# Two graph attention layers on one core: other first and last steps, and eight scores and exponentials a step early

## The chip, the cores and the metric

The kernel runs on one NeuronCore of a Trainium2 chip. The engines named here are TensorE (PE, matmuls; its weight loads are PEld), VectorE (DVE), ScalarE (ACT), GpSimd (POOL) and SyncE (SP), whose queue starts all DMA transfers of this kernel. The metric is the device time of one launch in microseconds.

## The reference

x is (16, 512, 256) in float32, adj a symmetric 512 x 512 matrix of zeros and ones. Two layers follow one another, each with 8 heads of 32 columns:

```python
h = relu(layernorm(x))
attn = softmax(where(adj == 0, -inf, q @ k.T / sqrt(32)))       # per batch entry and head
o = (attn @ v) @ w_proj + b_proj
x = x + o + layernorm(o) * gamma + beta                          # layer 0
...
h = relu(layernorm(x))
x = x + (softmax(q @ k.T / sqrt(32) + (1 - adj) * -1e9) @ v) @ Wo + bo   # layer 1, q, k, v with bias
```

## The kernel before

**Units and steps.** A unit is one batch entry in one layer; there are 32. The kernel is a pipeline of steps t.c = -3 to 32. In a step, the code of unit t.c + d stands under `t.has(d)`. A step has 8 slots of 4 quarters, written (s, q); each engine runs its own list in that order, and tables such as `QK_AT` say at which place an operation stands. Engines meet only through semaphores. In step c:

- unit c + 3: x is loaded into `x_in`; VectorE takes statistics (`tile_stats`, L649, `tile_moments`), GpSimd makes rstd by a power of -0.5 and the shift (L473 to L495), ScalarE normalises (`centre`, L578).
- unit c + 2: TensorE transposes (L893), ScalarE and VectorE evict a high and a low f16 part (`ht_hi`, `ht_lo`), TensorE projects q and k, 24 matmuls of 512 columns (L908) into the two `work` banks, and ScalarE and VectorE evict high and low parts again (`qk_parts`). SyncE stacks them with three transfers per pair of heads (`stack_pair`, L353).
- unit c + 1: scores by query (L859), one 512-wide matmul for each of 32 (head, tile) places, each followed on VectorE by mask and row maximum in one operation (L667). The maxima of four heads are turned by a matmul (`turn_max`, L928), negated (L676) and placed by DMA as row 97 of the stack (`place_max`, L359). V is projected (L920).
- unit c: scores by key, 32 places. For each a bank among three gets the mask, either copied there by ScalarE (L587, an S in the string `LAID_BY`) or by a matmul with the identity (L848, a T), then the score (L849); ScalarE takes the exponential into `prob` (L611). GpSimd adds the four tiles of a head in two additions (`sum_head`, L484, L488), heads 4 to 7 of the last unit excepted, which VectorE adds (`sum_last`, L789, L793). TensorE multiplies by v into the bank `pv` (L873, f32, four heads side by side): heads 0 to 3 ("even") in step c, the others ("odd") in step c + 1.
- unit c - 1: TensorE sums over partitions (`sum_rows`, L886), VectorE copies the sums out (L332), two transfers fold them to 128 x 32, VectorE takes reciprocals (L682), and they go through HBM and back, spread over partitions (L368 to L375). VectorE multiplies them into the heads (L689), TensorE projects (`project_out`, L936), VectorE adds the residual (L699, layer 1).

**Before the steps.** GpSimd makes constants (`pool_consts`). VectorE splits the q/k/v weights of both layers into high and low f16 parts (`split_weights`, L639, L642) and makes `mask_q`. After step -2 TensorE transposes the mask (L1026), VectorE copies it out (L817), then splits the second layer's weights; three matmuls mark the score banks (L1033); a product of `bias_v` and the second output weights (L1040) is joined to the output bias (L829). Then step -1 begins.

**Step starts.** In the first three and in the last steps TensorE's step begins with `banks_free`, which waits until every use of the work banks in the step before has been evicted.

**After the steps.** Step 32 has only the odd heads of unit 31, its sums and its projection. SyncE then waits for the stores.

## Time and profile before

| | |
|---|---|
| median of 3 runs | 1384.97 us (1384.77 to 1385.15) |
| the profiled execution: time, span | 1386.8 us, 1385.0 us |
| TensorE, ScalarE, GpSimd, VectorE busy | 94%, 83%, 83%, 81% |
| step -1 starts (first score by query) | 34.25 us |
| step 0 starts (first score by key) | 62.93 us |
| last exponential ends | 1351.43 us |

The span is the time from the first to the last instruction of the profiled execution; the execution's own time is 1.8 us more, and the span is within 0.1 us of the median of the runs without a profile. Times in the trace are counted from the span's start. A matmul's record is longer than what it costs when the next one follows at once, so matmuls are costed by the distance of their starts.

### The profile page before, as it was taken

To read this page: it belongs to the slowest core of one execution; us is meant where nothing else is said; L and a number is where in the kernel's file an instruction comes from. 1 tells how busy PE (TensorE), PEld (TensorE's weight loads), DVE (VectorE), ACT (ScalarE), POOL (GpSimd) and SP (SyncE) were. 2 spreads that over 40 slices of the span, in tenths; PEclk is the share of its full clock that TensorE was granted. 3 is DMA by queue.
4 is the path that set the end of the run, shared out by engine and by line. 5 is a ranking of instruction groups with operands and counts; after the bars stand their busy time and mean duration, and the time that the engine had idled before them with its cause. 6 is when DMAs were issued, how large, how long until landed. Compare 5 with 4: busy or idle time off the path is not lost.

```text
span 1385.0 us, 25072 instructions
## 1 busy us (share of the span) xinstructions
PE 1303.2 (94%) x7497; PEld 578.0 (42%) x7497; DVE 1126.1 (81%) x3027; ACT 1154.9 (83%) x2127; POOL 1154.2 (83%) x795
## 2 busy tenths in 40 slices
PE   4899999999999999999999999999999999999983
PEld 2334444444444444444444444444444444444322
DVE  4877889889889889889888988788888888777741
ACT  2398988889888888888899899999999999998840
POOL 4088799999999999999999998888988888888770
PEclk9899999999999999999999999999999999999997
DMA  5322233442333442332343333344333333432111
GB/s 171 87 63 67 67 90 89 108 108 64 89 95 85 103 108 71 89 95 81 100 107 80 94 109 86 97 108 108 83 77 97 100 89 98 108 92 73 38 47 62
DMA packets 103751, 124.06 MB, mean 90 GB/s; under 512 B 19648, under 2 KB 69824, under 8 KB 103616
## 3 DMA queue, kind: packets, MB, share of 16 engines
q1 hardware_dynamic: 103616, 122.46, 33.2%
q8 instruction: 60, 0.98, 0.3%
q14 instruction: 75, 0.61, 0.1%
HBM read 54.00 MB, written 17.30 MB: 51 GB/s over the span
## 4 chain that ended last, share of the span: by engine, by line
PE 78%; DVE 8%; ACT 5%; issue 4%; DMA 3%; POOL 2%; SPq 0%; DVEq 0%; ACTq 0%; POOLq 0%
PE pv L873 16%; PE score_k L849 14%; PE score_q L859 14%; PE work L908 11%; PE work L920 6%; PE score_k L848 5%; PE work L886 4%; PE work L936 4%; DVE unused L667 3%; DVE x_res L721 2%; ACT prob L611 2%; PE work L893 2%; DMA recip<-recip_rows 2%; ACT centred L578 1%; PE work L928 1%
## 5 line engine op out<-in xcount | busy, mean ns | idle before, releaser
L667 DVE CUSTOM_DVE_ANT_0 unused<-score_q,mask_q 128x512 bf16<-128x512 f32 x1024 | 682.6, 685 | 175.8 <-PE score_q L859 172.8
L611 ACT ACTIVATE prob<-score_k 128x512 f32<-128x512 f32 x1024 | 587.6, 591 | 123.6 <-PE score_k L849 120.3
L484 POOL TENSOR_TENSOR half_sum<-prob 128x1024 f32<-128x1024 f32 x252 | 603.4, 2394 | 53.6 <-ACT prob L611 31.0
L488 POOL TENSOR_TENSOR prob_sum<-half_sum 128x512 f32<-128x512 f32 x252 | 336.5, 1335 | 89.1 <-PE work L886 71.7
L849 PE MATMUL score_k<-stack 97*128 97x512 f16 x1024 | 391.0, 382 | 10.6 <-ACT score_k L587 7.1
L859 PE MATMUL score_q<-stack 96*128 96x512 f16 x1024 | 391.4, 383 | 9.4 <-DVE row_max L667 5.7
L587 ACT ACTIVATE score_k<-mask_k 128x512 f32<-128x512 bf16 x590 | 352.3, 601 | 17.7
L873 PE MATMUL pv<-prob,v 128*32 128x512 f32 x2048 | 247.7, 602 | 2.8 <-DVE x_res L699 2.8
L849 PEld LDWEIGHTS score_k<-stack 97*128 97x128 f16 x1024 | 99.6, 97 | 172.4 <-issue 82.8
L848 PE MATMUL score_k<-mask_k,ident_b 128*128 128x512 bf16 x434 | 165.5, 381 | 1.8 <-ACT prob L611 1.7
L859 PEld LDWEIGHTS score_q<-stack 96*128 96x128 f16 x1024 | 100.7, 98 | 131.4 <-DVE row_max L667 43.6
L873 PEld LDWEIGHTS pv<-prob,v 128*32 128x32 f32 x2048 | 54.2, 109 | 134.4 <-issue 126.3
L908 PE MATMUL work<-ht_hi,w_lo 128*128 128x512 f16 x256 | 97.7, 384 | 0.0
L936 PE MATMUL work<-w_o,heads_even 128*128 128x256 f32 x256 | 78.4, 387 | 20.0 <-DVE heads_odd L689 19.3
L667 DVE DVE_READ_ACCUMULATOR2_ANT row_max<- 128x1 f32 x1024 | 83.6, 82 | 0.0
L578 ACT ACTIVATE centred<-x_in,shift,rstd 128x256 f32<-128x256 f32 x128 | 72.2, 595 | 13.3 <-POOL shift L495 12.6
L908 PE MATMUL work<-ht_hi,w_hi 128*128 128x512 f16 x256 | 78.2, 387 | 1.6 <-DVE ht_lo L745 1.4
L936 PE MATMUL work<-w_o,heads_odd 128*128 128x256 f32 x256 | 77.3, 384 | 0.0
L908 PE MATMUL work<-ht_lo,w_hi 128*128 128x512 f16 x256 | 77.3, 383 | 0.0
L848 PEld LDWEIGHTS score_k<-mask_k,ident_b 128*128 128x128 bf16 x434 | 42.1, 97 | 74.1 <-ACT prob L611 32.6
L893 PE MATMUL work<-ident_f,centred 128*128 128x128 f32 x256 | 40.6, 283 | 26.8 <-ACT centred L578 14.5
L936 PEld LDWEIGHTS work<-w_o,heads_even 128*128 128x128 f32 x256 | 49.5, 195 | 38.8 <-DVE heads_odd L689 20.7
(84 smaller groups left out, 1453.8 us busy)
## 6 DMA issues: line engine op xcount, KB each, us to landing
stack<-qk_parts SPq DMA_DIRECT2D x384, 128.0 KB, 2.4
x_in<-x SPq DMA_DIRECT2D x32, 512.0 KB, 6.9
recip<-recip_rows SPq DMA_DIRECT2D x64, 256.0 KB
x_res<-x SPq DMA_DIRECT2D x32, 512.0 KB, 5.4
x<-x_res SPq DMA_DIRECT2D x16, 512.0 KB, 3.3
out<-x_res SPq DMA_DIRECT2D x16, 512.0 KB, 3.2
prob<-w_qkv SPq DMA_DIRECT2D x2, 768.0 KB, 7.8
prob<-adj SPq DMA_DIRECT2D x1, 1024.0 KB, 8.3
```

The costliest lines, as they stand in the source:

```text
L484: pool.tensor_tensor(half_sum[:], prob[:, h, 0:2, :], prob[:, h, 2:4, :], ALU.add).then_inc(half_done, 1)
L488: pool.tensor_tensor(prob_sum[:, h, :], half_sum[:, 0, :], half_sum[:, 1, :], ALU.add).then_inc(sum_done, 1)
L578: last = nc.scalar.activation(centred[:, n, :], x_in[:, n, :], ACT.Identity, bias=shift[:, n:n + 1], scale=rstd[:, n:n + 1])
L587: nc.scalar.activation(score_k[n % K_BANKS][:], mask_k[:, n % TILES, :], ACT.Copy).then_inc(mask_laid, 1)
L611: nc.scalar.activation(prob[:, s, q, :], score_k[(4 * s + q) % K_BANKS][:], ACT.Exp, scale=1.0 / (ROOT * S_SCALE)).then_inc(prob_done, 1)
L667: nc.vector.tensor_tensor_reduce(out=unused[:, q % 2, :], in0=score_q[q % 2][:], in1=mask_q[:, q, :], scale=1.0, scalar=-3.0e38, op0=ALU.a ...
L848: nc.tensor.matmul(bank[:], ident_b[:], mask_k[:, q, :], start=True, stop=False)
L849: nc.tensor.matmul(bank[:], k_stack[t.parity(0)][0:STACK + 1, s, PARTS * q:PARTS * (q + 1)], q_stack[t.parity(0)][0:STACK + 1, s, :], star ...
L859: nc.tensor.matmul(score_q[q % 2][:], q_stack[t.parity(1)][0:STACK, s, PARTS * q:PARTS * (q + 1)], k_stack[t.parity(1)][0:STACK, s, :], st ...
L873: last = nc.tensor.matmul(pv[HEAD * j:HEAD * (j + 1), :], v[t.parity(d)][:, k, HEAD * h:HEAD * (h + 1)], prob[:, h, k, :], start=(k == 0), ...
L908: last = nc.tensor.matmul(work[m % 2][:], w[:, k, PARTS * m:PARTS * (m + 1)], ht[:, k, :], start=(n == 0), stop=(n == 5))
L936: last = nc.tensor.matmul(dst, heads_of(t, -1, half)[:, PARTS * n:PARTS * (n + 1)], w_o[t.layer(-1)][:, half, :], start=(half == 0), stop= ...
```

## The change

What goes on at the start:

- GpSimd's identity in f16 goes; two small operations (a product and a power) are issued behind its constants.
- TensorE issues 18 matmuls of 512 columns on the identity before step -2 and 14 more after the mask's transposes, into a `work` bank that nobody reads. The three bank-marking matmuls and their semaphore go.
- In step -2 the q/k projection uses four banks (`qk_bank`), waits for `ht_lo` only at its second part, and the wait for the first weight split moves to its start.
- ScalarE makes the high part of the second layer's weights and copies the masks, at (6, 2) of step -2. VectorE takes the statistics of unit 1 after its part of step -2, then makes the low part.
- The bias product goes to the bank `pv`; its join moves to (1, 0) of step -1.
- In step -1 the even maxima of unit 0 are turned, negated and placed at (4, 1) and (4, 2), not at (6, 2), through `pv` (`max_bank`). SyncE places them ahead of the pairs 0 and 1 of unit 1. Scores 0 to 7 by key, their masks and exponentials stand in the last eight places of step -1; the other 24 are spread over the 32 places of step 0 (`keys_at`).

At the end:

- `banks_free` goes; some waits become finer.
- Head 7 of unit 30 is summed by VectorE in step 31 (`sum_late`). Of unit 31, VectorE makes only the first addition of every head (`halve_last`); matmuls with a block of ones sum the rest over tiles and partitions and leave the sums spread over partitions (`spread_sums`). VectorE takes reciprocals 512 or 256 columns wide from the bank; no transfer is in between.
- The last projection is split by halves into four banks, the odd heads are normalised in two halves straight from `pv`, and the output is stored in two transfers. The residual of unit 31 is loaded and biased in step 31.
- ScalarE lays 11 masks of unit 31, not 3.

```diff
+LAST = UNITS - 1
...
+LAST_HALF_AT = ((2, 1), (2, 2), (3, 0), (3, 3), (4, 3), (5, 3), (6, 3), (7, 3))
+LAST_RECIP_AT = (6, 1)
+LAST_SPREAD_AT = (5, 2)
...
-LAID_BY = ('TSSSTSSSSTSTTSSTTSTSSSTSSTSTTTTT', 'SSSTSSSSSSTTSSTSTSTTSSSTSSTSSSTT', 'SSSTTTTTTTTTTTTTTTTTTTTTTTTTTTTT')
-POOL_CONSTS = 9
+LAID_BY = ('TSSSTSSSSTSTTSSTTSTSSSTSSTSTTTTT', 'SSSTSSSSSSTTSSTSTSTTSSSTSSTSSSTT', 'SSTTSTTSTTSTTSTTSTTSTTSTTSTTSTTT')
+POOL_CONSTS = 8
+BIAS_AT = (1, 0)
+EARLY = 8
+FIRST_MAX_AT, FIRST_NEGATE_AT, FIRST_LAID_AT = (4, 1), (4, 2), (5, 0)
+WARM_EARLY, WARM_LATE = 18, 14
...
+    return t.c == LAST or (t.c == LAST - 1 and h == HEADS - 1)
+def keys_at(t, s, q):
+    i, total = 4 * s + q, 4 * SLOTS
+    if t.c == -1:
+        return [(t.next(), i - total + EARLY)] if i >= total - EARLY else []
+    if t.c == 0:
+        return [(t, n) for n in range(EARLY + i * (total - EARLY) // total, EARLY + (i + 1) * (total - EARLY) // total)]
+    return [(t, i)] if t.has(0) else []
...
+        def qk_bank(t, m):
+            return (score_k + [pv])[m] if t.c == -2 else work[m % 2]
+        def max_bank(t, d):
+            return pv if t.c == -1 else work[0]
...
+        dead = stack[(LAST - 1) % 2][:, :, :, :].rearrange("p a h n -> p (a h n)").bitcast(F32)
+        last_half = [prob_sum[:, :, :].rearrange("p (j i) n -> p j i n", i=2),
+                     dead.rearrange("p (j i n) -> p j i n", j=4, i=2)]
...
+        last_out = (work[1], work[0], score_k[0], score_k[1])
...
+                if t.c == LAST:
+                    load_residual(t, 0)
+                if t.c == -1:
+                    need(sp, neg_max_done, 1)
+                    place_max(t, 1, 0)
...
+            n, dst = LAST % 2, tokens(out, BATCH - 1)
+            for k in range(2):
+                tiles = slice(2 * k, 2 * k + 2)
+                sp.wait_ge(tile_added, 2 * k + 2)
+                sp.dma_start(dst[:, tiles, :], x_res[n][:, tiles, :]).then_inc(stored[n], 16)
+            sp.wait_ge(stored[1 - n], 16 * (UNITS // 2))
+            sp.wait_ge(stored[n], 16 * (UNITS // 2 + 1))
...
+            pool.tensor_tensor(warm[:], eps[:], minus_one[:], ALU.mult).then_inc(warmed, 1)
+            pool.wait_ge(warmed, 1)
+            pool.tensor_tensor(warm[:], eps[:], minus_half[:], ALU.pow).then_inc(warmed, 1)
+            pool.wait_ge(warmed, 2)
...
+                    if s == SLOTS - 1 and t.c == LAST:
+                        bias_residual(t, 0)
...
+            def copy_masks():
+                for n in range(2):
+                    act.wait_ge(mask_turned, n + 1)
+                    nc.scalar.activation(mask_k[:, 2 * n:2 * n + 2, :].rearrange("p t n -> p (t n)"),
+                                         score_q[n][:].bitcast(BF16), ACT.Copy).then_inc(mask_k_done, 1)
...
+                        if t.c == -2 and (s, q) == CENTRE_AT[0]:
+                            act.wait_ge(w_loaded[1], 16)
+                            nc.scalar.activation(w_hi[1][:], w_in[1], ACT.Copy, scale=W_SCALE).then_inc(w_high, 1)
+                            copy_masks()
...
-                        if t.has(0):
-                            need(act, score_k_ready, t.count(32, 0, 4 * s + q + 1))
-                            if q == 0:
...
-                        n = 4 * s + q + K_BANKS
-                        if n < 32 and t.has(0):
-                            lay_mask(t, n)
-                        if (s, q) == (7, 2) and t.has(1):
+                        for u, n in keys_at(t, s, q):
+                            exponential(u, n)
+                        if (s, q) == (7, 2) and t.has(1) and t.c >= 0:
                             lay_mask(t.next(), 0)
-                        if (s, q) == (7, 3) and t.has(1):
+                        if (s, q) == (7, 3) and t.has(1) and t.c >= 0:
                             lay_mask(t.next(), 1)
                             lay_mask(t.next(), 2)
+                        if t.c == -1 and (s, q) == FIRST_LAID_AT:
+                            for n in range(K_BANKS):
+                                lay_mask(t.next(), n)
...
+                need(dve, prob_done, 32 * (LAST - 1) + 4 * h + 4)
+                nc.vector.tensor_tensor(half, prob[:, h, 0:2, :], prob[:, h, 2:4, :], ALU.add).then_inc(late_half_done, 1)
+                need(dve, late_half_done, 1)
+                need(dve, denom_ready, LAST - 1)
+                nc.vector.tensor_tensor(prob_sum[:, h, :], half[:, 0, :], half[:, 1, :], ALU.add).then_inc(late_sum_done, 1)
+            def halve_last(h):
+                need(dve, prob_done, 32 * LAST + 4 * h + 4)
+                need(dve, denom_ready, LAST)
+                nc.vector.tensor_tensor(last_half[h // 4][:, h % 4, :, :], prob[:, h, 0:2, :], prob[:, h, 2:4, :], ALU.add
+                                        ).then_inc(last_half_done, 1)
+            def reciprocals_last(g, columns):
+                need(dve, sums_spread[g], 1)
+                need(dve, heads_done, 2 * LAST - 1 + g)
+                nc.vector.reciprocal(recip[g][:, columns], score_q[g][:, columns]).then_inc(last_recip[g], 1)
...
+            def normalise_last_odd(n, columns):
+                need(dve, last_recip[1], n + 1)
+                need(dve, pv_done, 4 * UNITS)
+                need(dve, proj_ready, 2 * LAST)
+                nc.vector.tensor_tensor(heads_odd[:, columns], pv[:, columns], recip[1][:, columns], ALU.mult
+                                        ).then_inc(heads_done, 1)
+            def add_last(n):
+                need(dve, out_ready, n + 1)
+                need(dve, res_biased, 2 * UNITS)
+                res = x_res[LAST % 2][:, n, :]
+                nc.vector.tensor_tensor(res, last_out[n][:, 0:DIM], res, ALU.add).then_inc(tile_added, 1)
...
+            def last_of(s, q):
+                if (s, q) == (0, 1):
+                    sum_late(HEADS - 1)
+                if (s, q) in LAST_HALF_AT:
+                    halve_last(LAST_HALF_AT.index((s, q)))
+                if (s, q) == LAST_RECIP_AT:
+                    reciprocals_last(0, slice(0, TOKENS))
+            def finish_last():
+                normalise_last_even()
+                for n in range(2):
+                    columns = slice(n * DIM, (n + 1) * DIM)
+                    reciprocals_last(1, columns)
+                    normalise_last_odd(n, columns)
+                for n in range(TILES):
+                    add_last(n)
...
-            for n in range(2):
-                dve.wait_ge(mask_turned, n + 1)
-                nc.vector.tensor_copy(mask_k[:, 2 * n:2 * n + 2, :].rearrange("p t n -> p (t n)"),
-                                      score_q[n][:].bitcast(BF16)).then_inc(mask_k_done, 1)
-            split_weights(1)
-            dve.wait_ge(mask_k_done, 2)
+            dve.wait_ge(x_loaded, 16 * 2)
+            dve.wait_ge(moments_done, 4)
+            for k in range(2):
+                tile_stats(Step(-2), x_in, stats, stats_done, k)
+            dve.wait_ge(shift_done, 1)
+            tile_moments(Step(-2), stats, moments, (stats_done, moments_done), 8)
+            split_low(1)
             dve.wait_ge(consts_loaded, CONSTS)
...
+            def keep_warm(count):
+                wide = ident_b[:, :].unsqueeze(1).to_broadcast([PARTS, TILES, PARTS])
+                for _ in range(count):
+                    nc.tensor.matmul(work[0][:].rearrange("p (t n) -> p t n", t=TILES), ident_b[:], wide, start=True, stop=True)
...
-            def banks_free(t):
-                for semaphore, per, d, extra in ((ht_lo_done, 2, 2, 0), (qk_lo_done, 4, 2, 0),
-                                                 (v_done, 2, 1, 0), (neg_max_done, 2, 0, 1), (proj_done, 2, -1, 0)):
-                    need(pe, semaphore, min(t.count(per, d, extra), per * UNITS))
...
+            def spread_sums(g):
+                need(pe, last_half_done, 4 * g + 4)
+                need(pe, max_done, 32 * UNITS)
+                for i in range(2):
+                    for j in range(4):
+                        last = nc.tensor.matmul(score_q[g][HEAD * j:HEAD * (j + 1), :], ones_f[:, 0:HEAD],
+                                                last_half[g][:, j, i, :], start=(i == 0), stop=(i == 1))
+                last.then_inc(sums_spread[g], 1)
...
+            def project_last(half):
+                for n in range(TILES):
+                    if half == 0 and n == 0:
+                        need(pe, heads_done, 2 * LAST + 1)
+                        need(pe, proj_done, 2 * LAST)
+                        need(pe, prob_done, 32 * UNITS)
+                    if half == 1 and n % 2 == 0:
+                        need(pe, heads_done, 2 * LAST + 2 + n // 2)
+                    heads = heads_odd if half else heads_even[LAST % 2]
+                    last = nc.tensor.matmul(last_out[n][:, 0:DIM], heads[:, PARTS * n:PARTS * (n + 1)], w_o[1][:, half, :],
+                                            start=(half == 0), stop=(half == 1))
+                    if half:
+                        last.then_inc(out_ready, 1)
+            def finish_last(t):
+                times_v(t, -1, 1, 0)
+                spread_sums(1)
+                times_v(t, -1, 1, 1)
+                project_last(0)
+                project_last(1)
...
-                if (t.c < 2 or t.c > UNITS - 4):
-                    banks_free(t)
+                if t.c == UNITS:
+                    finish_last(t)
+                    return
                 for s in range(SLOTS):
                     for q in range(QUARTERS):
-                        if t.has(0):
-                            scores_by_key(t, s, q)
+                        for u, n in keys_at(t, s, q):
+                            scores_by_key(u, n // 4, n % 4)
...
-                            if part == 0:
+                            if t.c == -2:
+                                if m == 0 and part == 0:
+                                    need(pe, w_split, 1)
+                                    need(pe, ht_hi_done, 2)
+                                if m == 0 and part == 1:
+                                    need(pe, ht_lo_done, 2)
+                            elif part == 0:
...
-                        if (s, q) == EVEN_MAX_AT and t.has(1):
+                        if t.c == -1 and (s, q) == FIRST_MAX_AT:
+                            need(pe, bias_joined, 1)
+                            turn_max(t, 1, 0)
+                        if (s, q) == EVEN_MAX_AT and t.has(1) and t.c >= 0:
...
-            pe.wait_ge(w_split, 1)
+            keep_warm(WARM_EARLY)
...
-            pe.wait_ge(mask_k_done, 2)
-            for bank in score_k:
-                last = nc.tensor.matmul(bank[:], ident_b[:], mask_k[:, 0, :], start=True, stop=True)
-            last.then_inc(banks_marked, 1)
-            pe.wait_ge(w_split, 2)
+            turn_masks()
+            keep_warm(WARM_LATE)
...
+            pe.wait_ge(qk_lo_done, 4)
             for h in range(HALVES):
-                last = nc.tensor.matmul(score_q[0][:, 0:DIM], bias_v_cols[:, h, :], w_o[1][:, h, :],
+                last = nc.tensor.matmul(pv[:, 0:DIM], bias_v_cols[:, h, :], w_o[1][:, h, :],
...
-            pe.wait_ge(bias_joined, 1)
+            pe.wait_ge(w_split, 2)
+            pe.wait_ge(mask_k_done, 2)
```

## Rows read from the trace of the kernel before

**Rows 1.** The page: busy time by engine, the clock in 40 slices, one costly group

```profile
PE 1303.2 (94%) x7497; PEld 578.0 (42%) x7497; DVE 1126.1 (81%) x3027; ACT 1154.9 (83%) x2127; POOL 1154.2 (83%) x795
...
PEclk9899999999999999999999999999999999999997
...
L667 DVE CUSTOM_DVE_ANT_0 unused<-score_q,mask_q 128x512 bf16<-128x512 f32 x1024 | 682.6, 685 | 175.8 <-PE score_q L859 172.8
```

**Rows 2.** Stretches: length, busy (count) of PE, PEld, DVE, ACT, POOL; clock; DMA share; GB/s

```profile
14.16:25.83 11.67, 10.25 (x36) 4.77 (x37) 5.14 (x14) 2.98 (x5) 8.48 (x6) 1.00 0.16 48
25.83:34.25 8.42, 3.72 (x23) 2.07 (x20) 5.43 (x10) 2.56 (x5) 0.00 (x0) 0.77 0.61 137
34.25:62.93 28.68, 24.11 (x91) 9.27 (x92) 25.23 (x77) 7.74 (x14) 1.60 (x4) 0.77 0.28 64
62.93:98.60 35.67, 33.25 (x178) 14.25 (x178) 28.13 (x86) 32.10 (x61) 26.92 (x18) 1.00 0.31 69
98.60:1315.77 1217.17, 1189.79 (x6954) 530.66 (x6953) 1033.66 (x2808) 1087.90 (x2003) 1083.57 (x732) 1.00 0.34 90
```

**Rows 3.** Timeline, start: start us, us, engine, line, operation, idle before

```profile
8.20 3.15 POOL L476 TENSOR_TENSOR rstd<-var_eps,minus_half 128x4 f32<-128x4 f32 x1
...
11.95 2.07 ACT L578 ACTIVATE centred<-x_in,shift,rstd 128x256 f32<-128x256 f32 x4 [9.94 <-POOL shift L495]
...
22.33 1.01 POOL L476 TENSOR_TENSOR rstd<-var_eps,minus_half 128x4 f32<-128x4 f32 x1
```

**Rows 4.** Timeline of the first q/k projection and its last eviction

```profile
19.20 1.06 PE L908 MATMUL work<-ht_lo,w_hi 128*128 128x512 f16 x2
...
20.05 1.06 PE L908 MATMUL work<-ht_hi,w_hi 128*128 128x512 f16 x2
...
23.91 0.59 PE L908 MATMUL work<-ht_lo,w_hi 128*128 128x512 f16 x2
...
24.34 0.59 PE L908 MATMUL work<-ht_hi,w_hi 128*128 128x512 f16 x2
...
26.46 0.69 DVE L755 SCALAR_TENSOR_TENSOR qk_parts<-work,qk_parts 128x512 f16<-128x512 f32 x1 [0.60 <-ACT qk_parts L563]
```

**Rows 5.** Timeline between that projection and step -1

```profile
27.07 1.28 DVE L817 COPY mask_k<-score_q 128x1024 bf16<-128x1024 bf16 x2
...
28.27 0.95 DVE L639 TENSOR_SCALAR w_hi<-prob 128x1536 f16<-128x1536 f32 x1
...
29.25 1.76 DVE L642 SCALAR_TENSOR_TENSOR w_lo<-prob,w_hi 128x1536 f16<-128x1536 f32 x1
30.92 0.16 DVE L823 TENSOR_SCALAR bias_qk<-bias_in 128x4 f32<-128x4 f32 x1
...
31.62 2.04 PE L1040 MATMUL score_q<-w_o,bias_v_cols 128*128 128x256 f32 x4 [2.39 <-DVE bias_v_cols L825]
```

**Rows 6.** Timeline of ScalarE in step 31

```profile
1328.37 4.57 ACT L611 ACTIVATE prob<-score_k 128x512 f32<-128x512 f32 x9
```

**Rows 7.** Timeline of steps 31 and 32

```profile
1331.98 2.58 DVE L789 TENSOR_TENSOR x_in<-prob 128x1024 f32<-128x1024 f32 x1 [2.33 <-ACT prob L611]
...
1344.49 1.21 DVE L789 TENSOR_TENSOR x_in<-prob 128x1024 f32<-128x1024 f32 x1
...
1359.61 1.93 PE L886 MATMUL work<-prob_sum,pick 128*32 128x512 f32 x16
...
1364.67 0.35 DVE L682 RECIPROCAL sums<-sums 128x32 f32<-128x32 f32 x1 [2.39 <-DMA sums<-recip]
...
1374.19 0.69 DVE L689 TENSOR_TENSOR heads_odd<-heads_odd,recip 128x512 f32<-128x512 f32 x1 [1.96 <-DMA recip<-recip_rows]
...
1381.31 0.38 SPq L390 DMA_DIRECT2D out<-x_res  x1
```

**Rows 8.** Waits of TensorE, 1200 to 1356: us in total, times, longest

```profile
PE work L936 <- DVE heads_odd L689: 5.9, 1, 5.9
PE score_k L849 <- DVE x_res L699: 3.3, 3, 1.1
```

184 lines of the change are left out of this document (110 added, 74 removed).

## The prediction

> **What bounds the kernel now.** I read the busy shares and the clock line of the page first [rows 1], then the busy time by stretch [rows 2], then the timeline of both ends. The reader is to see in [rows 1] that TensorE is busy 94% of the span, at full clock in all but the ends. [Rows 2] say where the other time is: from 98.6 to 1315.8 us, thirty steps of 1217.17 / 30 = 40.6 us, TensorE has work 1189.8 of 1217.2 us. The change leaves those steps as they are. Outside them are 98.6 us before and 69.2 us after, in which every engine waits. So the forecast is about two chains of single waits, at the start and at the end, and a start that comes earlier moves all that follows by the same amount, since the middle is paced by TensorE and not by a clock time.
>
> **The start before step -1 (34.25 us).** The chain is: load x, statistics, GpSimd's reciprocal root, centring, turning, the first q/k projection, its eviction, then mask copies, the second weight split and the bias sum, all on VectorE.
> - *GpSimd's first use.* The first rstd took 3.15 us, the second 1.01 [rows 3]; the warm operations move the surplus, 2.1 us, into the time in which x is loading. The bounds are 0 (VectorE's weight split, which runs beside the first one, was the cause) and 2.1. I take 2.1: centring starts near 9.8, not 11.95, and lasts 2.07. Turning starts at 11.9.
> - *Clock.* The projection's matmuls start every 0.427 us up to 23.4 and every 0.216 from there (two every 0.85 or 0.43) [rows 4]. The page's granted clock says full speed over all of that; the spacing says 1.2 GHz first. 24 matmuls take 8.3 us; all fast 5.2, all slow 10.2. The 18 warm matmuls start near 2.1 us and, at a mixture of the two spacings, end near 8 to 9.8. Then TensorE is idle for 2 to 4 us before it turns. In [rows 2] an idle stretch costs the clock: 0.77 over 25.83 to 34.25, in which TensorE did 3.7 us of work. So I expect only part of the warmth to survive: projection 6.5 us, between 5.2 and 8.3.
> - *Banks and waits.* Four banks in place of two, and the high terms start without ht_lo: 0.7 us (one VectorE eviction, [rows 4]). Turning 1.9, two evictions of 0.6 partly behind it, then the projection from 14.3 to 20.8 (before: 17.52 to 25.83). qk_lo is done 1.35 later (ScalarE, VectorE), at 22.2; before at 27.15 [rows 4], which is 26.46 + 0.69.
> - *Behind it on VectorE*: statistics and moments of unit 1 are now here (1.9 us), then one weight split of 1.76, then bias_qk and bias_v_cols, 0.56 [rows 5]: 26.4. The mask copies (1.28) and the high split (0.95) have gone to ScalarE, which has nothing else until centring; it ends them by 24.8. TensorE's bias product follows, 2.04 us before [rows 5] and 1.2 if the clock is full; the bias join leaves the front of the step. The 14 warm matmuls take 3.0 us at full clock and lie in the wait for VectorE. Their 6.0 at half clock would reach 27.6, 1.2 past bias_v_cols. SyncE's three stack transfers for pair 0 are issued from 22.2 and land near 26.5, just in time.
> - Step -1 starts at 28.0, not 34.25: **6.2 us** (4 to 9).
>
> **Step -1 (28.7 us before).** VectorE is busy 25.2 of it [rows 2]: it is the bound, and the bias join adds 0.42. A full clock from its start takes about 2 us of VectorE's waits away. But now the last eight slots hold eight scores and exponentials. ScalarE's evictions start 0.51 us apart [rows 6]; in these slots it has 2 for v, 4 centrings, 8 exponentials and 6 masks: 20 x 0.51 = 10.2 us, against 8 x 0.69 = 5.5 of VectorE's maxima [rows 1]. TensorE can leave when the mask for score 7 is laid, some 6.9 us after slot 24 (at 20.5): 27.4 to 28. I take 27.9, **0.8 us** less; 0 to 2 is the range. The even maxima are turned at slot (4, 1), and their copy to the stack stands on SyncE in front of the pairs of unit 1. It waits for a VectorE operation at (4, 2), those pairs for one at (5, 1), so nothing is held up.
>
> **Step 0 (35.67 us before).** ScalarE was busy 32.1 us of it in 61 instructions, TensorE 33.3 [rows 2], and it began with TensorE held by ScalarE. After, 24 scores, 13 masks, 32 scores by query and 24 projections are left: 93 x 0.216 = 20.1 us, and 24 half-wide ones (2.6), transposes (0.9), two halves of pv (3.7, each a little under the sums of the same shape in [rows 7]) and the maxima (0.3): 27.6. ScalarE loses 14 x 0.51 = 7.1 and keeps some 3.5 from the step before: 28.5. With 1.5 us of waits, about what a middle step has, it lasts 30: **5.5 us** less (3 to 7). GpSimd's sums of unit 0 start as soon as head 0 is there, also earlier, and were 26.9 us of this step; they end before step 1 wants them.
>
> Start: 6.2 + 0.8 + 5.5 = **12.5 us** (7 to 17).
>
> **Step starts 29 to 31.** The function that waits for all work banks goes. It stood three times with 1.1 us for the last projection's VectorE operation, 3.3 in all [rows 8]. The waits now stand at the instructions that need them, behind other matmuls. I take **3 us** (1 to 3.3). The first steps show no such wait.
>
> **Step 31 and the end (69.2 us before).** Three things go. In step 31 TensorE stood 5.9 us for heads_odd [rows 8]: VectorE did unit 31's sums beside GpSimd, and the same addition took 2.58 us with GpSimd busy and 1.21 without it [rows 7]. Now GpSimd sums nothing of unit 31, and VectorE does eight first halves of 1.2 us; the reciprocals arrive near 1339, as before, and TensorE comes there near 1341. More masks are laid by ScalarE (11, not 3): ScalarE's pace is 0.51 x 1.34 = 0.68 us a score where TensorE needs 0.37, which costs about 1.2 us between the blocks of f32 matmuls. The spread of the first four heads' sums adds 1.9 us to TensorE. I get the last score at 1345.1 and its exponential by 1346.3.
>
> Then, on the old time axis: first half of pv (1.9) to 1348.2; VectorE, which had a 512-wide reciprocal, two halves and two evictions to do, ends its last half near 1348.5 to 1349; spread (1.93, as [rows 7]) to about 1350.8; second half of pv to 1352.7; even half of the projection 1.75 to 1354.4. Beside it VectorE: reciprocal of 256 columns, product, the same again, then two matmul pairs and the last addition. The price of a wide reciprocal is the open one: the 128x32 took 0.35 us [rows 7]. With 0.06 of it fixed it is 9.0 ns a column, 2.4 us for 256 and 4.7 for 512; with 0.16 fixed (a four-column operation took that, [rows 5]) 5.9 ns and 1.7. I take 2.3. So 1350.8 + 2 x (2.3 + 0.45) = 1356.3, 0.9 of matmuls, 0.5 of addition, 1357.7, and the store with what follows 3.7 [rows 7]: 1361.4. Before: the sums' way through three DMA steps, from 1361.5 to the start of the last product at 1374.2 [rows 7], and the projection behind it. **23.6 us** (18 to 26).
>
> The Trainium skill ("VectorE: DVE Perf Modes", section "First, the fixed hardware budget") says that a reciprocal is an iterative divide with a repeat count of 8. At the page's 0.96 GHz that would be 8.3 ns a column, an estimate of 2.1 us for 256; the sum by it ends 0.4 us earlier. By the row the rule holds about.
>
> The Trainium skill ("GPSIMD Engine Reference", section "Key points") says that GpSimd shares its SBUF interfaces with VectorE and contends with instructions of two SBUF inputs. The 2.58 and 1.21 above agree; by the rule the halves stay at 1.2 us only while GpSimd adds no residual, which it does once for unit 31 near 1339, an estimate of 1 us in the chain above.
>
> **Sum.** 12.5 + 3 + 23.6 = 39.1; the profiled span is 1385.02 and the median 1384.97, the same: 1346.
>
> **Rivals.**
> - *The start is given back by ScalarE and the clock (0.15).* Warm matmuls end too early (clock falls, 24 matmuls take 8.3 us again, step -1 is at 1.2 GHz as before) and ScalarE's 10.2 us in eight slots lengthen step -1 by 2 us. For it: clock 0.77 in both stretches of [rows 2]. Against: 14 more warm matmuls right before the step. The start gives 6 us: 1352.
> - *VectorE becomes the bound of the end (0.12).* Reciprocals at 4.7 and 2.4 us, halves at 2.5 rather than 1.2 when GpSimd adds residuals, the last half 4 us late, the spread behind it: the end gives 18: 1352 to 1354.
> - *Starting earlier gains nothing, because GpSimd paces the first steps (0.05).* It is busy 83% [rows 1]. Against: it starts earlier too and TensorE never stood for it at a step start. 1358.
> - *More than I sum (0.07).* Both step -1 and the projection fully warm, reciprocals at 1.7: 1338.
> - *Slower (0.02).* The middle steps get one more collision of GpSimd and VectorE on the path each, 2.58 against 1.21: 30 x 1.37 = 41 us, 1387. It decides from 39.1 / 30 = 1.3 us a step. Nothing that these steps issue is changed; only addresses are.
> - *My forecast, 1341 to 1351: 0.59.*
>
> **Numbers.** 1346; the range reaches to the second rival's upper end and the fourth's: 1338 to 1355. Within 0.2% (2.8 us) is what this kernel's measurement can tell from no change. Slower by more 0.02, the same 0.02 (all three gains nearly cancelled by the last rival), faster 0.96.
>
> **What would show it.** In the profile after: first rstd near 1 us and centring near 10; q/k projection over before 21.5; step -1's first score by query at 27 to 29; step 1's start at 85 to 88 (old 98.6); no TensorE wait for x_res at step starts; the last exponential's end 15 us before the end of the span; no transfer of sums between them; 128x256 reciprocals of 1.7 to 2.4 us. I am wrong if a middle step is no longer 40.6 us, or if the first warm matmuls hold TensorE past 12 us.

## The result, and the profile after

The changed kernel took 1362.93 us (median of 4 runs, 1360.06 to 1363.74), the kernel before 1385.06 on the same chip: 0.9832 of its time, 95% interval 0.9813 to 0.9851. That is 1.7% less and clear of the noise, but 17 us later than the forecast and outside its range. The profiled execution has a span of 1361.24 us, 23.8 less than before; 39.1 were forecast. It goes into the parts of the prediction's sum like this. A step is counted here from one unit's first score by query to the next one's, so step 0 before runs from 63.36 to 97.65 us and lasts 34.29.

| | before | after | gained | forecast |
|---|---|---|---|---|
| step -1 starts | 34.25 | 31.18 | 3.1 | 6.2 |
| step -1 lasts | 29.11 | 33.82 | -4.7 | 0.8 |
| step 0 lasts | 34.29 | 35.27 | -1.0 | 5.5 |
| steps 1 to 27 | | | -0.5 | 0 |
| step starts 29 to 31 | | | 3.2 | 3 |
| from unit 31's first key score to the end | 69.25 | 45.58 | 23.7 | 23.6 |

The end and the step starts came as forecast. The start, which should have given 12.5 us, took 2.6. Neither of the two things that the prediction had named as its refutation happened: a middle step takes 40.5 us (1215.39 over 30), and the first warm matmuls end at 7.5 us. What failed is the start's sum. First the page, to be held against [rows 1]: TensorE is busy 96%, not 94%, but the clock is down at the start, and the maxima cost VectorE the same.

```profile
PE 1310.4 (96%) x7534; PEld 578.2 (42%) x7534; DVE 1129.9 (83%) x3029; ACT 1162.4 (85%) x2137; POOL 1136.7 (84%) x785
...
PEclk8799999999999999999999999999999999999999
...
L742 DVE CUSTOM_DVE_ANT_0 unused<-score_q,mask_q 128x512 bf16<-128x512 f32 x1024 | 682.6, 685 | 182.1 <-PE score_q L994 179.3
```

Then the stretches, with the columns of [rows 2]: the projection, the time up to step -1, steps -1 and 0, the middle, the end.

```profile
14.06:24.53 10.47, 9.69 (x33) 4.60 (x33) 3.23 (x5) 2.98 (x5) 6.96 (x2) 0.62 0.19 54
24.53:31.18 6.65, 5.02 (x36) 2.94 (x34) 4.73 (x15) 3.80 (x4) 2.93 (x4) 1.00 0.50 113
31.18:65.00 33.82, 26.11 (x101) 10.08 (x100) 25.77 (x79) 14.49 (x27) 4.63 (x7) 0.77 0.33 76
65.00:100.27 35.27, 33.13 (x164) 13.45 (x163) 26.85 (x82) 26.88 (x51) 23.89 (x17) 0.88 0.26 59
100.27:1315.66 1215.39, 1190.97 (x6957) 531.07 (x6957) 1035.30 (x2807) 1087.20 (x2004) 1082.96 (x731) 1.00 0.34 91
1315.66:1361.24 45.58, 40.05 (x232) 14.01 (x230) 28.27 (x32) 23.70 (x44) 8.06 (x6) 0.95 0.23 71
```

The middle is the middle of before. At the start the clock is at 0.62, 0.77 and 0.88, and ScalarE has twice its old work in step -1 (14.49 us, 7.74 in [rows 2]).

The timeline of the first 12 us says why centring did not start earlier than in [rows 3]. These are GpSimd's rows:

```profile
2.40 1.02 POOL L515 TENSOR_TENSOR warm<-eps,minus_half 128x4 f32<-128x4 f32 x1
7.06 0.93 POOL L520 TENSOR_TENSOR var_eps<-moments,eps 128x4 f32<-128x4 f32 x1 [3.64 <-DVE moments L732]
8.07 3.28 POOL L523 TENSOR_TENSOR rstd<-var_eps,minus_half 128x4 f32<-128x4 f32 x1
```

and these VectorE's beside them:

```profile
6.97 0.96 DVE L708 TENSOR_SCALAR w_hi<-prob 128x1536 f16<-128x1536 f32 x1
7.96 1.76 DVE L717 SCALAR_TENSOR_TENSOR w_lo<-prob,w_hi 128x1536 f16<-128x1536 f32 x1
10.08 1.23 DVE L950 TENSOR_SCALAR mask_q<-prob 128x2048 bf16<-128x2048 f32 x1 [0.36 <-DMA prob<-adj]
```

The reader is to see that the warm power, the first of the launch, takes 1.02 us, and the one that counts takes 3.28, as in [rows 3]. The addition ends 0.06 us after `w_hi`, the power 0.04 after `mask_q`. So no first use was paid; GpSimd was held by VectorE, as e4 will show.

TensorE's timeline, to be held against [rows 4]: the warm matmuls stop at 7.5 us, TensorE is idle for 6.5, and the projection again begins at half speed (two starts in 0.85 us).

```profile
2.10 5.44 PE L1054 MATMUL work<-ident_b 128*128 128x512 bf16 x18 [2.10 <-POOL ident_b L510]
14.06 1.97 PE L1030 MATMUL work<-ident_f,centred 128*128 128x128 f32 x8 [6.52 <-ACT centred L634]
16.80 1.01 PE L1045 MATMUL score_k<-ht_hi,w_hi 128*128 128x512 f16 x2 [0.78 <-ACT ht_hi L601]
...
21.88 0.66 PE L1045 MATMUL score_k<-ht_hi,w_hi 128*128 128x512 f16 x2
```

The timeline around step -1's start, all engines, against [rows 5]: unit 1's `var_eps` stands beside VectorE's `w_lo` and takes 1.57 us, ScalarE's centring starts only with the step, and TensorE's first transposes wait for it.

```profile
28.01 1.57 POOL L520 TENSOR_TENSOR var_eps<-moments,eps 128x4 f32<-128x4 f32 x1 [6.99 <-issue]
...
31.25 2.07 ACT L634 ACTIVATE centred<-x_in,shift,rstd 128x256 f32<-128x256 f32 x4 [2.73 <-POOL shift L542]
...
33.38 1.11 PE L1030 MATMUL work<-ident_f,centred 128*128 128x128 f32 x4 [1.82 <-ACT centred L634]
```

At the other end of step -1 TensorE waits for masks behind centrings and exponentials in ScalarE's queue, and step 0 opens with a wait for the last centring:

```profile
61.39 0.39 PE L984 MATMUL score_k<-stack 97*128 97x512 f16 x1 [1.15 <-ACT score_k L643]
62.54 0.39 PE L984 MATMUL score_k<-stack 97*128 97x512 f16 x1 [0.54 <-ACT score_k L643]
64.17 0.61 PE L984 MATMUL score_k<-stack 97*128 97x512 f16 x1 [0.96 <-ACT score_k L643]
...
66.81 1.11 PE L1030 MATMUL work<-ident_f,centred 128*128 128x128 f32 x4 [1.18 <-ACT centred L634]
```

The matmul of 64.17 is recorded with 0.61 us and that of 62.54 with 0.39: in between, at 63.0, the granted clock fell. It stayed down until 73.2, and the first four places of step 0 took 6.4 us (3.4 before), the wait of 1.18 us among them.

The end, against [rows 6] and [rows 7]:

```profile
1343.62 3.35 DVE L880 RECIPROCAL recip<-score_q 128x512 f32<-128x512 f32 x1
...
1348.17 0.60 ACT L657 ACTIVATE prob<-score_k 128x512 f32<-128x512 f32 x1 [0.16 <-PE score_k L984]
...
1350.67 1.90 PE L1103 MATMUL score_q<-stack,ones_f 128*32 128x512 f32 x16
...
1352.64 1.76 DVE L880 RECIPROCAL recip<-score_q 128x256 f32<-128x256 f32 x1 [1.21 <-PE score_q L1103]
...
1356.55 0.42 DVE L894 TENSOR_TENSOR heads_odd<-pv,recip 128x256 f32<-128x256 f32 x1
...
1357.77 0.86 DVE L902 TENSOR_TENSOR x_res<-score_k,x_res 128x256 f32<-128x256 f32 x2
```

No transfer stands between the last exponential and the store. TensorE's waits from 1200 to 1356 us, against [rows 8]: those for `heads_odd` and `x_res` are gone, and one for ScalarE's masks has come.

```profile
PE score_k L984 <- ACT score_k L643: 3.5, 8, 1.1
```

### The profile page after: what moved, and what is told of

It reads as the page before. It is cut to its first block, busy times and chain, and to the rows that moved or that the text cites. A ratio compares the mean times of both kernels' runs of the same rounds, so it can differ in the third digit from the quotient of the medians.

```text
span 1361.2 us, 25133 instructions
## 1 busy us (share of the span) xinstructions
PE 1310.4 (96%) x7534; PEld 578.2 (42%) x7534; DVE 1129.9 (83%) x3029; ACT 1162.4 (85%) x2137; POOL 1136.7 (84%) x785
## 4 chain that ended last, share of the span: by engine, by line
PE 76%; POOL 8%; ACT 6%; DVE 5%; issue 4%; DMA 0%; DVEq 0%; POOLq 0%; ACTq 0%
PE pv L1010 16%; PE score_k L984 14%; PE score_q L994 13%; PE work L1045 11%; PE work L1075 5%; PE score_k L983 5%; PE work L1023 4%; POOL half_sum L531 3%; PE work L1091 3%; ACT prob L657 3%; DVE unused L742 2%; POOL prob_sum L535 2%; DVE x_res L796 2%; PE work L1030 2%; ACT centred L634 2%
## 5 line engine op out<-in xcount | busy, mean ns | idle before, releaser
L531 POOL TENSOR_TENSOR half_sum<-prob 128x1024 f32<-128x1024 f32 x247 | 589.8, 2388 | 53.9 <-ACT prob L657 31.7
L984 PE MATMUL score_k<-stack 97*128 97x512 f16 x1024 | 392.1, 384 | 12.3 <-ACT score_k L643 12.2
L535 POOL TENSOR_TENSOR prob_sum<-half_sum 128x512 f32<-128x512 f32 x247 | 330.2, 1337 | 85.0 <-PE work L1023 67.7
L643 ACT ACTIVATE score_k<-mask_k 128x512 f32<-128x512 bf16 x598 | 357.2, 601 | 18.0
L1045 PE MATMUL work<-ht_hi,w_lo 128*128 128x512 f16 x248 | 94.4, 380 | 0.0
L634 ACT ACTIVATE centred<-x_in,shift,rstd 128x256 f32<-128x256 f32 x128 | 72.4, 594 | 17.7 <-POOL shift L542 16.9
L1091 PE MATMUL work<-w_o,heads_even 128*128 128x256 f32 x248 | 74.1, 379 | 0.6 <-ACT v L348 0.6
L1045 PE MATMUL work<-ht_hi,w_hi 128*128 128x512 f16 x248 | 74.5, 381 | 0.0
L1045 PE MATMUL work<-ht_lo,w_hi 128*128 128x512 f16 x248 | 73.8, 379 | 0.0
L1091 PE MATMUL work<-w_o,heads_odd 128*128 128x256 f32 x248 | 73.6, 378 | 0.0
L1030 PE MATMUL work<-ident_f,centred 128*128 128x128 f32 x256 | 41.3, 287 | 20.5 <-DVE proj L782 10.2
L1023 PE MATMUL work<-prob_sum,pick 128*32 128x512 f32 x496 | 59.6, 598 | 0.4 <-POOL prob_sum L535 0.4
```

The lines of the kernel that those rows point to most:

```text
L531: pool.tensor_tensor(half_sum[:], prob[:, h, 0:2, :], prob[:, h, 2:4, :], ALU.add).then_inc(half_done, 1)
L535: pool.tensor_tensor(prob_sum[:, h, :], half_sum[:, 0, :], half_sum[:, 1, :], ALU.add).then_inc(sum_done, 1)
L643: nc.scalar.activation(score_k[n % K_BANKS][:], mask_k[:, n % TILES, :], ACT.Copy).then_inc(mask_laid, 1)
L984: nc.tensor.matmul(bank[:], k_stack[t.parity(0)][0:STACK + 1, s, PARTS * q:PARTS * (q + 1)], q_stack[t.parity(0)][0:STACK + 1, s, :], star ...
L1023: last = nc.tensor.matmul(work[1][HEAD * j:HEAD * (j + 1), :], pick[:, g, :], prob_sum[:, 4 * g + j, :], start=(g == 0), stop=(g == 1))
L1045: last = nc.tensor.matmul(qk_bank(t, m)[:], w[:, k, PARTS * m:PARTS * (m + 1)], ht[:, k, :], start=(n == 0), stop=(n == 5))
```

## The experiments

Fifteen kernels ran, in four groups. "Step 1" is the start of unit 2's scores by query in the profile (97.65 us before, 100.27 in the changed kernel); "tail" is the time from unit 31's first key score to the end (69.25 and 45.58). Ratios are to the kernel before, measured beside each group on the same chip; its median there was 1385.1 to 1387.5 us, so medians of different groups can be set against each other only to some 2 us, and each time stamp comes from one execution.

| kernel | median, us | ratio, interval | step -1 | step 0 | step 1 | tail |
|---|---|---|---|---|---|---|
| changed | 1362.93 | 0.9832, 0.9813 to 0.9851 | 31.18 | 65.00 | 100.27 | 45.58 |
| e1 tail only | 1357.30 | 0.9791, 0.9777 to 0.9806 | 32.78 | 61.49 | 95.77 | 43.97 |
| e2 no early | 1357.66 | 0.9795, 0.978 to 0.9811 | 30.73 | 61.26 | 95.51 | 45.77 |
| e3 centre ahead | 1357.66 | 0.9796, 0.978 to 0.9812 | 30.18 | 62.21 | 95.61 | 45.63 |
| e4 shift first | 1359.39 | 0.9812, 0.9798 to 0.9827 | 30.49 | 64.61 | 98.91 | 43.97 |
| e5 stats early | 1359.01 | 0.9792, 0.9777 to 0.9806 | 29.62 | 60.67 | 95.96 | 45.78 |
| e6 shift, memset | 1358.17 | 0.9782, 0.9766 to 0.9799 | 25.34 | 59.46 | 93.82 | 43.97 |
| e7 fixed, no early | 1351.04 | 0.9738, 0.9724 to 0.9753 | 25.66 | 54.76 | 89.22 | 44.51 |
| e8 fixed, early | 1350.63 | 0.973, 0.9714 to 0.9746 | 25.82 | 55.74 | 89.14 | 43.99 |
| e9 no warm | 1360.42 | 0.9818, 0.9803 to 0.9832 | 29.82 | 62.54 | 97.71 | 45.56 |
| e10 long warm | 1357.51 | 0.9795, 0.978 to 0.9809 | 27.67 | 60.69 | 95.88 | 45.77 |
| e11 e8, old masks | 1348.58 | 0.9727, 0.9711 to 0.9743 | 26.79 | 56.86 | 90.26 | 42.59 |
| e12 e8, filler | 1347.48 | 0.9724, 0.971 to 0.9739 | 25.50 | 54.46 | 87.08 | 43.97 |
| e13 filler only | 1359.17 | 0.9807, 0.9791 to 0.9824 | 30.75 | 63.33 | 98.69 | 44.34 |
| e14 e7, filler | 1348.72 | 0.9733, 0.9718 to 0.9747 | 25.60 | 52.94 | 87.23 | 44.58 |
| e15 all | 1345.24 | 0.971, 0.9695 to 0.9724 | 24.81 | 53.77 | 86.40 | 42.57 |

**Which part loses: e1, e2.** e1 has the old start and the new end; e2 sets `EARLY = 0`, all else as changed.

```diff
-EARLY = 8
+EARLY = 0
```

> The start of the kernel before (constants, masks, weight splits, work banks, no early scores, no warm matmuls, the wait for the banks in steps -1 to 1) with the changed step starts 29 to 31 and the changed end. Theory A (the start is a loss of 3 to 4 us in itself, and the end gains what its own chain sums to): unit 1's scores by query start near 63.4 us as before, the last unit's first score by key to the end of the span 45.6 us, total 1385 - 27 = 1358 us. Theory B (a start that comes earlier or later is made up later, and the end's gain depends on the start): total 1361 to 1363 us, as the full change.

> The full change with EARLY = 0: no score and exponential of unit 0 in step -1, all 32 in step 0. Theory A (ScalarE's 20 instructions in the last eight places of step -1 are what lengthens it, and step 0 gives little back because its own end waits for ScalarE): the last eight places of step -1 take 5.7 us, not 8.2, step 0 no low clock near 63 to 73 us, step 1 starts near 96.5 us, not 100.3, total 1357 to 1359 us. Theory B (the clock and the late centring cost it, the early scores are right): step 1 starts later than 100.3 us, total 1364 us or more.

Theory A holds in both. The end alone gives 1357.3 us, 5.6 less than the whole change. In the profiles, whose spans lie 7.6 us apart, 4.5 of it are there at step 1, 1.0 is step 1 itself, and 1.6 the tail, where the clock fell in the one and not in the other. e1's start is not quite the old one in time: step 1 stands at 95.77, 1.9 us ahead of the kernel before and not level with it as expected. 0.36 of that is an earlier centring; the rest is not explained. Against the kernel before, the changed start loses 2.6 us, as said. Without the early scores the loss is gone too, and the last eight places of step -1 take 5.45 us where the changed kernel takes 8.2. The early scores, in this kernel, are worth less than nothing.

**What the centrings cost: e3.** In step -1 ScalarE centres unit 2 at (5, 1), ahead of the exponentials.

```diff
                         for n, place in enumerate(CENTRE_AT):
+                            if t.c == -1:
+                                place = (5, 1)
```

> The full change, with unit 2's four centrings at place (5, 1) of step -1, ahead of the early exponentials, in a stretch in which ScalarE is idle 2.45 us. Theory A (ScalarE's queue in the last eight places is the cause): those places take 6.2 to 7 us, not 8.2, the transposes at the start of step 0 do not wait for the centring (they waited 1.8 us behind the step's first matmuls), step 1 starts 3 us or more earlier, at 97 us or less, total 1358 to 1360 us. Theory B (TensorE and VectorE set those places): step 1 starts within 1 us of 100.3 us.

Steps -1 and 0 take 65.4 us, not 69.1 (counted from 30.18 and 31.18), with the early scores in place, as theory A has it (though step -1's last eight places take 7.2 us, 0.2 above its range): most of their harm was the order in ScalarE's queue.

**GpSimd against VectorE: e4, e6.** e4 lets VectorE wait for unit 0's shift before it splits the weights; e6 also lets GpSimd's two fills of the stacks wait for `mask_q`.

```diff
             step(Step(-3))
+            dve.wait_ge(shift_done, 1)
             split_high(0)
...
-                pool.wait_ge(centred_done, 1)
+                pool.wait_ge(mask_made, 1)
```

> The full change, with VectorE waiting for GpSimd's shift of unit 0 before it splits the first weights. Theory A (VectorE's two weight operations beside it slow GpSimd's addition from 0.20 to 0.93 us and its power from 1.01 to 3.28 us, not a first use): var_eps 0.20 us and rstd 1.01 us, centring starts near 8.9 us, not 11.93, and step -1 near 28.5, not 31.2. Theory B (the first real use costs it whatever VectorE does, and the warm operations did not reach it): rstd 3.2 us again, centring near 11.9 us, the weight split 4 us later and nothing gained.

> The kernel e4 with GpSimd's two 3.5 us fills of the stack row issued behind VectorE's mask operation, not behind the centring. Theory A (VectorE's mask operation took 4.05 us in e4, 1.23 without it, because those fills ran beside it, and the projection's low terms waited 2.5 us for what stood behind it): mask 1.23 us, projection without a gap from 12.7 us, step -1 at 28 to 28.5 us where e4 had 30.5, total 1357 us. Theory B (the mask operation is slow for another reason): 4 us again, step -1 at 30.5 us.

e4's timeline, GpSimd and then VectorE:

```profile
7.06 1.01 POOL L523 TENSOR_TENSOR rstd<-var_eps,minus_half 128x4 f32<-128x4 f32 x1
...
10.79 8.04 POOL L586 MEMSET stack<- 1x4096 f16 x2 [2.17 <-ACT centred L634]
```

```profile
9.65 1.76 DVE L717 SCALAR_TENSOR_TENSOR w_lo<-prob,w_hi 128x1536 f16<-128x1536 f32 x1
11.33 4.05 DVE L951 TENSOR_SCALAR mask_q<-prob 128x2048 bf16<-128x2048 f32 x1
15.30 1.27 DVE L820 SCALAR_TENSOR_TENSOR ht_lo<-work,ht_hi 128x512 f16<-128x512 f32 x2
```

The power takes 1.01 us and centring starts at 8.66, as the prediction had hoped from the warm operations. But now VectorE is the one that is held: `mask_q` takes 4.05 us beside a GpSimd fill of one partition, and `ht_lo` is late by as much. So theory A was right for the power, and e4's step -1 was still late. e6 takes the second hold away (`mask_q` 1.22) and step -1 starts at 25.34, 5.8 us earlier than in the changed kernel and more than was expected. Half of that is another thing. TensorE is now idle for 2.7 us ahead of its transposes and not for 6.5, and the clock does not fall there:

```profile
11.13 1.09 PE L1031 MATMUL work<-ident_f,centred 128*128 128x128 f32 x8 [2.67 <-ACT centred L634]
13.05 0.59 PE L1046 MATMUL score_k<-ht_hi,w_hi 128*128 128x512 f16 x2 [0.83 <-ACT ht_hi L601]
```

Centring is 2.9 us earlier than in the changed kernel, the transposes take 0.9 us less and the 24 matmuls 2.1 less (5.6, not 7.7). The profiled execution of e6 was the fastest of its four by 2.9 us; the median, 1358.17, is 1.2 above the 1357 that was expected.

**Unit 1's statistics: e5.** They go back to their old places, ahead of unit 0's part.

```diff
-                if at == STATS_AT[0] and t.has(3) and t.c != -2:
+                if at == STATS_AT[0] and t.has(3):
...
-            for k in range(2):
-                tile_stats(Step(-2), x_in, stats, stats_done, k)
...
```

> The full change with unit 1's statistics and moments back inside VectorE's part of step -2. Theory A (they were moved behind the projection's evictions, and with them GpSimd's shift and the centring of unit 1, so that TensorE, two instructions into step -1, waits 2.2 us for it): unit 1 is centred before step -1 starts, the first eight places of step -1 take 7.2 us, not 9.1, step -1 starts at 30 to 30.5 us, total 1359 to 1361 us. Theory B (the statistics stand in front of the low parts of q and k and delay them as much): step -1 starts at 32 us or later, nothing gained.

Unit 1's centring starts at 27.81, 1.8 us before the step (it ends 0.3 us into it), and the step's first eight places take 6.3 us, not 9.1: theory A.

**Together: e7, e8.** Both have e5 and e6; e7 has `EARLY = 0`, e8 has the early scores and e3.

> The full change with the edits of e5 and e6 and EARLY = 0. Theory A (the losses of the start add up: 3 us of GpSimd's power, 2.2 of the centring, 4 of the early scores): step -1 near 27 us, step 1 near 91 us, total 1352 to 1354 us. Theory B (they hide one another, the first loads or the clock bound the start next): step 1 at 94 us or later, total 1356 us.

> The full change with the edits of e3, e5 and e6, so eight early scores with the centrings ahead of them. Theory A (the early scores move work of ScalarE from a step that it does not bound over its whole length, so they are worth 0 to 1 us): step 1 within 1 us of the kernel without them. Theory C (once the centrings are ahead of them they are worth what step 0 loses in instructions, 8 scores and 2 masks or 2.2 us of TensorE): step 1 2 to 4 us earlier than without them.

Step 1 starts at 89.22 and 89.14, 11 us before the changed kernel's. The early scores, even in the right order, give 0.08 us, the lower end of theory A. (e8's centrings are in the new order, e7's in the old one, where nothing early stands behind them.)

**The clock: e9, e10, e12, e13.** e9 has no warm matmuls, e10 has 42 early ones instead of 18. e12 is e8, e13 the changed kernel, with one unread matmul at each place of slots 0 to 3 of step -1 and of slots 6, 7, 0 and 1 around step 0's start.

```diff
                         if t.has(1):
                             scores_by_query(t, s, q)
+                        if t.c == -1 and s < 4:
+                            fill(score_k[2])
+                        if (t.c == -1 and s >= 6) or (t.c == 0 and s < 2):
+                            fill(pv)
```

> Theory A (the 32 idle matmuls are worth little, since the low clock comes back before the projection of unit 0 has run): without them the projection of unit 0 starts at 16.8 us as with them, step -1 starts within 1 us of the changed kernel's 31.2 us, step 1 within 1.5 us of its 100.3 us, and the median is 1361 to 1364 us. Theory B (they raise the clock where it counts, as the prediction assumed in part): the projection and the work up to step -1 take 2 us more or longer, step -1 starts at 33 us or later, and the median is 1365 us or more. Theory C (they do harm, because their busy time is followed by a fall of the clock later): step -1 starts at 31 us, but the low clock of 63 to 73 us is gone or earlier, step 1 starts 2 us or more before 100.3 us, and the median is 1358 to 1361 us.

> The early idle matmuls are 42 instead of 18, so that they last to the end of unit 0's centring at about 16 us. Theory A (the clock fell at 11.8 us because TensorE was idle from 7.5 us on): the clock stays up over the projection, its 24 matmuls take 5.2 us and not 7.7 us, step -1 starts at about 29 us (31.2 us in the changed kernel), step 1 at 98 to 99.5 us, median 1359 to 1362 us. Theory B (the path from the projection to step -1 is set by evictions and transfers, not by TensorE): the matmuls are faster but step -1 starts within 0.7 us of 31.2 us, and the median is 1361 to 1364 us. Theory C: the clock falls anyway within the projection, and nothing changes.

> The best version so far (e8) with matmuls that nobody reads: one at each place of slots 0 to 3 of step -1, and of slots 6 and 7 of step -1 and 0 and 1 of step 0, so that TensorE isn't idle between the scores by query, which wait for VectorE. Theory A (the low clock in step -1 and at the start of step 0 is due to TensorE's idle time there, and costs 1 to 3 us): the clock stays up from about 30 to 38 us and from 54 to 61 us, step 1 starts 1 to 3 us before e8's 89.1 us, median 1347.5 to 1350 us. Theory B (VectorE and ScalarE set the pace of these stretches, so that the clock costs nothing, and the filler stands in the way): step 1 starts within 1 us of 89.1 us or up to 3 us later, median 1350.5 to 1354 us.

> The changed kernel with nothing but the filler matmuls of e12 (one at each place of slots 0 to 3 of step -1, of slots 6 and 7 of step -1 and of slots 0 and 1 of step 0). Theory A (the low clock from 32 to 46 us and from 63 to 73 us is a cost of its own, as the 6.4 us for the first four places of step 0 against 3.4 us before suggest): the clock stays up, step -1 and step 0 together take 64 to 66.5 us and not 69.1 us, step 1 starts 2.5 to 5 us before 100.3 us, median 1357.5 to 1361 us. Theory B (in the changed kernel the stretches are set by the late centring and by ScalarE's queue, and the clock only shows it): the two steps take 68 us or more, median 1361.5 us or more.

e9 came out earlier than the changed kernel, not because warm matmuls harm. In its profile x landed at 4.58 us, not at 5.09, and this half microsecond decided who held whom. GpSimd's and VectorE's rows:

```profile
6.83 1.05 POOL L523 TENSOR_TENSOR rstd<-var_eps,minus_half 128x4 f32<-128x4 f32 x1
7.96 1.73 POOL L540 TENSOR_TENSOR scaled<-moments,rstd 128x4 f32<-128x4 f32 x1
```

```profile
6.85 0.99 DVE L708 TENSOR_SCALAR w_hi<-prob 128x1536 f16<-128x1536 f32 x1 [0.45 <-DMA prob<-w_qkv]
7.87 1.76 DVE L717 SCALAR_TENSOR_TENSOR w_lo<-prob,w_hi 128x1536 f16<-128x1536 f32 x1
```

The power got in 0.02 us ahead of `w_hi` and took 1.05; the product behind it came 0.09 after `w_lo`, and took 1.73 instead of 0.20. Counted from centring, step -1 starts 19.8 us later in e9 and 19.3 in the changed kernel, but step 1 87.7 and 88.3: the half microsecond that the warm matmuls give is gone again by step 1. The median and step 1 lie where theory C had them, the worth of the warm matmuls where theory A had it. Theory C's reason is not shown: the low clock at the start of step 0 is there in e9 too, at 60.3 instead of 63.0, with the step itself 2.5 us earlier. The ratios of the two kernels, 0.9818 and 0.9832, overlap in their intervals. Whether x lands earlier because TensorE is silent, or by chance, is open; in kernels with warm matmuls it landed between 4.77 (e15) and 5.27 us (e13, e14).

In e10 TensorE is busy until its transposes, the clock does not fall, and the 24 matmuls take 5.3 us (15.73 to 21.02), not 7.7; step -1 starts at 27.67 and step 1 at 95.88, both earlier than theory A had them. Of the 3.5 us the matmuls are 2.4, the transposes 0.9 (1.09 us, not 1.97), and centring started 0.25 earlier. In e12 there is no low clock between 16.6 us and the last microsecond, and step 1 starts 2.1 us before e8's: theory A. In e13 the median fits theory A, but steps -1 and 0 take 67.9 us, just short of theory B's 68: with unit 1's centring late TensorE still has its wait, and the clock still fell at 31.5 and at 65.7.

**The early scores at full clock: e14.** e7 with the filler.

> The fixed start with the filler matmuls, without the early scores and exponentials (EARLY = 0); e12 is the same with them (its centrings of unit 2 also stand earlier, which only matters beside the early exponentials). Theory A (the early scores are worth nothing, at a full clock too: step 0's end waits for ScalarE's centrings in both, and what ScalarE does early in step -1 lengthens that step by as much): step 1 starts within 1 us of e12's 87.1 us, median 1346.5 to 1349 us. Theory B (their worth was hidden by the low clock at the start of step 0): step 1 starts at 88.5 to 92 us, median 1349.5 to 1353 us.

Stretches of e14 and of e12: step -1 up to its last eight places, these eight, step 0.

```profile
25.60:47.10 21.50, 19.30 (x93) 7.68 (x92) 20.54 (x64) 5.44 (x10) 1.61 (x4) 1.00 0.32 73
47.10:52.94 5.84, 5.38 (x26) 1.93 (x25) 5.39 (x17) 2.56 (x5) 0.00 (x0) 1.00 0.81 186
52.94:87.23 34.29, 32.64 (x178) 14.38 (x179) 27.22 (x83) 31.19 (x59) 26.14 (x18) 1.00 0.30 66
```

```profile
25.50:47.41 21.91, 19.65 (x95) 7.94 (x96) 20.96 (x65) 6.76 (x13) 1.60 (x4) 1.00 0.32 74
47.41:54.46 7.05, 6.40 (x32) 2.62 (x31) 4.86 (x16) 6.70 (x13) 2.35 (x2) 1.00 0.80 184
54.46:87.08 32.62, 31.24 (x169) 13.42 (x171) 26.79 (x82) 25.76 (x49) 24.56 (x17) 1.00 0.26 60
```

At full clock, too, the early work moves 1.67 us out of step 0 and 1.21 into the last eight places of step -1 and 0.41 into what stands ahead of them. That is the whole trade, 0.15 us at step 1, of which 0.10 were there at step -1: theory A. The medians of e12 and e14 lie 1.2 us apart; in the profiles 0.6 of it is the clock, which fell in e14's tail only.

**The masks of unit 31, and the sum: e11, e15.** e11 is e8 with `LAID_BY` as before, 3 masks by ScalarE and not 11; e15 is e12 with e11's edit and 26 early warm matmuls.

```diff
-LAID_BY = (..., 'SSTTSTTSTTSTTSTTSTTSTTSTTSTTSTTT')
+LAID_BY = (..., 'SSSTTTTTTTTTTTTTTTTTTTTTTTTTTTTT')
```

> This is the best version so far (the fixed start with early scores, e8) with the masks of unit 31 laid as before: ScalarE 3, TensorE 29. Theory A (in step 31 both engines are near their limit, and ScalarE's 8 masks more cost about what TensorE's 8 matmuls less save): TensorE has 8 x 0.216 = 1.7 us more, its waits for ScalarE's masks (about 1.2 us) go, and from the first key score of unit 31 to the end it takes 43.5 to 45 us, as against 44.0 us; median 1350 to 1352 us. Theory B (ScalarE's masks are what step 31 waits for): the stretch gets 1.5 us or more shorter, 42.5 us or less, median 1349 us or less. Theory C (TensorE is the bound): the stretch takes 45.5 us or more, median 1352 us or more.

> e12 with the masks of unit 31 laid as before (e11's edit) and 26 early idle matmuls instead of 18, so that TensorE is not idle for 2.7 us before its first transposes. Theory A (the causes add up): step 1 starts 0.5 to 1.5 us before e12's 87.1 us, the stretch from unit 31's first key score to the end takes 42.6 us (e11) and not 44.0 us, median 1345 to 1346.5 us, the prediction's time. Theory B (the early matmuls are worth nothing, or the clock falls at another place): step 1 at 86.5 to 88 us, median 1346 to 1347.5 us. Theory C (the masks' 1.4 us were chance): the stretch takes 43.5 us or more, median 1347 us or more.

The tail takes 42.59 and 42.57 us, against 43.99 and 43.97 with the new masks: that edit of the change costs 1.4 us, more than theory A and a hair less than theory B had it. (e11's median is 2 us below e8's, in another group; its profile's start was 1.0 us later than e8's.) TensorE's waits in the last stretch, first e8, then e11:

```profile
PE score_k L981 <- ACT score_k L643: 2.1, 3, 1.1
```

```profile
PE score_k L980 <- ACT prob L657: 0.5, 1, 0.5
```

TensorE's eight matmuls more (1.7 us by their spacing) lay in time in which it would have waited: of the tail it was busy 38.0 us in e8 and 38.7 in e11, and idle 6.0 and 3.9. e15 is the fastest kernel of all, 1345.24 us (1344.89 to 1345.49), as theory A has it. Its clock is at full speed from 5.5 us to the end; the stretch is step 0:

```profile
53.77:86.40 32.63, 31.25 (x169) 13.42 (x171) 26.79 (x82) 25.77 (x49) 24.57 (x17) 1.00 0.25 60
```

## Why the prediction was wrong where it was

**"GpSimd's first use", 2.1 us: wrong.** The prediction named the other cause, VectorE's weight split beside the power, as the bound of 0, and took 2.1. It was 0: 3.28 us after, with two warm operations ahead; 1.01 in e4, where VectorE waits. The second power of [rows 3] was fast because nothing on VectorE held it, not because it was the second. The prediction had the contention of the two engines measured for the end (2.58 against 1.21), and did not let it weigh between its two bounds here.

**"Clock: only part of the warmth survives", 6.5 us for the projection: too hopeful.** It took 7.7 (16.80 to 24.53), of 8.3 before. The reason given was right, and e10 shows it: without the idle stretch it takes 5.3. The idle stretch was put at 2 to 4 us and was 6.5, since the warm matmuls ended at 7.5 and centring had not moved; in e6, where it is 2.7, the clock stays up. So most of this term hangs on the one before it. In e9, without any warm matmuls, the same 24 take 7.3.

**"Step -1 starts at 28.0": 31.18.** The two terms above, 2.1 and 1.2 us, cover all of it.

**"1.9 us of statistics now stand here": the cost was counted, the lateness was not.** What is late next was not asked: unit 1's shift, on GpSimd beside `w_lo`, was ready at 31.22, the centring at 33.3, and TensorE, whose second piece of work in step -1 is turning it, stood 1.82 us, in which the clock fell (32.2). The first eight places took 9.1 us; in e5 they took 6.3. In the kernel before centring was over by 28.4.

**"Step -1, 0.8 us less": 4.7 more.** Of the 4.7, 1.9 are in the first eight places (the centring above), 2.4 in the last eight (8.2 us, 5.75 before) and 0.4 between. The prediction saw that ScalarE has too much in the last eight, 10.2 us by its sum, but took 6.9 us as the point at which TensorE may leave. Centrings of unit 2 stood in front of the masks, and step 0's transposes wait for the last of them. e3 removes this.

**"Step 0, 5.5 us less": 1.0 more, and 1.7 less at full clock.** This is the largest error, and it has two parts. The first is the step's old length: 35.67 is a stretch of [rows 2] that ends at 98.60, and step 1's first matmul stands at 97.21 in the kernel before.

```profile
97.21 0.38 PE L848 MATMUL score_k<-mask_k,ident_b 128*128 128x512 bf16 x1 [0.37 <-ACT prob L611]
```

Against the real 34.3 a step of 30 us would have given 4.3. The second is the 30. It was the longer of two sums, 28.5 us for ScalarE and 27.6 for TensorE, with 1.5 of waits, and the step runs by neither: with eight scores fewer and nothing late, in e12 and e15, it takes 32.6, and ScalarE is busy 25.8 of it. (The filler in it lies in waits: with it and without early scores the step takes 34.29, in e14, exactly as before.) In e12 its first two slots take 7.2 us, as before (7.3), and the gain of 1.7 is all in the other six. TensorE's waits in it that the profile names come to 1.2 us; which chain makes it 2.6 us longer than the forecast's 30 is not shown. The price of the low clock at its start was left out altogether: by e8 and e12 it is 0.8 us in step 0 and 1.0 in step -1. In the changed kernel the first four places lost 3.0 us, 6.4 instead of 3.4. Of these 1.4 go with the order of the centrings, since in e3 and e8, with the clock just as low, they take 4.9, and 1.0 with the clock (4.0 in e12).

**Steps 1 to 27: 0.5 us.** Step 1 took 42.0 us and not 40.95. In the timeline GpSimd's addition started 0.05 us ahead of VectorE's product, which took 2.86 us, and one score waited 0.89 for its maximum.

```profile
127.33 2.35 POOL L531 TENSOR_TENSOR half_sum<-prob 128x1024 f32<-128x1024 f32 x1
```

```profile
127.38 2.86 DVE L764 TENSOR_TENSOR heads_even<-heads_even,recip 128x512 f32<-128x512 f32 x1 [0.41 <-DMA recip<-recip_rows]
```

In e3's step 1 the product started first, by 0.13 us, and took 0.72; the step took 40.95. In all seventeen profiles the two go together: where the product takes 1.85 us or more (the changed kernel, e2, e4, e6, e7, e8, e11) the step takes 42.0, where it takes 0.7, 40.9 to 41.2. The rival "slower" of the prediction had such a collision in every middle step; with 1 us on the path it came in this one only.

**Step starts 29 to 31, 3 us: right, 3.2.** [Rows 8] of before had the three waits, and they are gone.

**The end, 23.6 us: right, 23.7, by errors that cancel.** From unit 31's first key score to its last it took 32.1 us; the forecast was 29.3, with 1.2 in it for ScalarE's masks. The masks cost 1.4 (e11). With the clock up the same stretch takes 30.5 (e1, e4, e8), so 1.2 us of the excess are not the clock's, and only 0.2 of them the masks'. Another 1.6 is a clock that was down from 1332.7 to 1336.1: where it falls 17 us after the first key score, as in e2, e3, e5, e9 and e10 too, the tail is 45.6 to 45.8 us; where it falls 15 us after (e7, e13, e14), 44.3 to 44.6; without a fall 44.0 (e1, e4, e6, e8, e12). Why it falls in some is open: TensorE has the same three waits for masks in this stretch, 2.1 us, in the changed kernel and in e8. In return the reciprocals of 256 columns took 1.76 us, by the prediction's lower row, not 2.3, which saves 1.1; the store, with what follows, took 2.6 us after the last addition and not 3.7; and the even half of the projection lay beside the reciprocals. The half additions stayed at 1.2 us; GpSimd's residual did hold VectorE once, on `heads_odd` of unit 30 (1.77 us at 1341.92).

**The rival "the start is given back by ScalarE and the clock", 1352,** named two of the mechanisms, and was too mild: it let the start keep 6 us, and had neither the hold of the two engines nor the late centring. With the causes mended, the median of e15 is 1345.2, the forecast's 1346. That is partly luck. Its step 1 stands at 86.4; the forecast, 12.5 us off 97.65, is 85.2. Step -1 starts 3.2 us before the forecast's time, step 0 gives 3.8 us less, and the tail, with the masks as before, gives 26.7 us and not 23.6.

From 1362.9 to 1345.2 it is 17.7 us. Along the chain of kernels, the holding of GpSimd and VectorE, the statistics and the order of the centrings take 12.3 (e8), the filler 3.1 (e12), the masks and the longer warm-up 2.2 (e15). Such differences add up by construction, and they are medians of different groups: by the ratios the three are 14.1, 0.8 and 1.9 us, by the profiled spans 12.7, 3.3 and 2.3. That the first three are most of it is shown; the filler's worth rests on its profile, in which step 1 starts 2.1 us earlier. Single edits by themselves give 5.3, 3.5, 3.9 and 4.8 us (e3, e4, e5 and e6), and the changed kernel's own four runs lie 3.7 us apart, the fastest with the highest mean granted clock (0.988, the others 0.986). A split finer than 2 us is not shown.

## What to carry to other kernels

When work is moved behind other work, follow its result to the next engine, and look at what that engine does first afterwards: the statistics cost 1.9 us where they stood and as much again, two engines on, at the first transpose. A first step whose engines take turns need not run by the sum of its busiest engine: a cut of eight scores there gave 1.7 us and cost 1.6 elsewhere. Count from the first instruction of one step to the first of the next before subtracting, and try an early start without its order problems before counting on it. When a first operation is slow, look at what the engine that it shares a path with does in the same microsecond before calling it a first-use cost. A hold ahead of TensorE can cost twice, once itself and once by the clock that falls in the idle stretch (e6).

## What the runs showed of the hardware

**GpSimd and VectorE hold each other, mostly until the one that was first is done.** A GpSimd operation that starts inside a VectorE one ends 0.04 to 0.06 us after it: 0.93 us for an addition of 0.20 (changed kernel), 1.73 for a product of 0.20 (e9), 3.28 for a power of 1.01 that met two of them. The other way round, beside a GpSimd fill of a single partition a VectorE operation of 1.23 us took 4.05 (e4), and beside a GpSimd addition a product of 0.7 took 2.86. In step 1 a lead of 0.05 us on one side or 0.13 on the other decides which it is (the changed kernel, e3). Half a microsecond in the landing of x so moved centring by 1.9 us.

The power does not fit "the first one in wins". In e9 it and `w_hi` start 0.02 us apart and run side by side, 1.05 and 0.99 us, neither of them held. In the changed kernel `w_lo`, which holds it, ends at 9.72; `mask_q` starts at 10.08, when the power has not ended, takes its usual 1.23 us, and the power ends 0.04 us after it. Both fit a power that meets VectorE only where it starts and where it ends, with 1 us of its own between them. That is a reading of two rows and was not tested.

The Trainium skill ("SBUF — State Buffer", section "SBUF: two separate sides") says that VectorE (in a 2-port mode, or with two SBUF inputs) and GpSimd share one pair of ports as an exclusive lock for the whole instruction, and that whichever starts first blocks the other. The additions, the products and the fill above agree, in both directions; the two rows of the power do not, and the measurement decides. Even so it points at the right rival: had the prediction asked it of the first power, it would have taken its bound of 0 and not 2.1 us.

**A low clock shows where the page says full speed.** In [rows 4] the matmuls are at half speed up to 23.4 us and the clock line is at 1.00. In the changed kernel the record is at 0.62 over the same work. The spacing of starts is the safer reading.

**The clock's falls come at other times in each execution.** In the changed kernel's profile they were at 11.8, 32.2, 63.0 and 1332.7 us, in e5's at 10.9, 34.8, 58.7 and 1328.4. TensorE had waited ahead of each, but the same waits in step 31 came with a fall in some profiles and without one in others, and there it costs 0.4 to 1.8 us by what lies under it. With filler in steps -1 and 0 and a long warm-up (e15) there was no fall, and four runs lay within 0.6 us; the changed kernel's lay within 3.7. e15 has no filler in step 31, so that part may be chance.
